# A graph kernel's last rows and its output: blends in PSUM, row weights by ScalarE, output by chunks

## The diff under test

The change concerns last_rows and what follows it.

- Units below alone (in_place) are blended into PSUM, over their own cosines, and weigh multiplies from there with adj into SBUF. PE's cosines of unit u wait for the weighing of u-2 instead of its blend. On DVE weigh(u) follows blend(u) directly; before it was weigh(u-1). Later units are as before.
- hot of a row is one tensor_tensor from an iota in PSUM, without edge weights. The 14 gathered tiles of the row are multiplied by their weights on ACT, in four parts placed between the row's units. ACT waits for the gather; PE's row sum waits for ACT.
- The plan has five units per row instead of six and eight more calls ahead of the first row; alone becomes 256.
- The partial l_o has one PSUM bank instead of two (the iota takes the other), and kept stands before the blend in its event.
- For the last 14 visits, after every second one, an output step for a chunk is added: PE turns seven tiles of sums_t, DVE computes the sum and the layer norm of 896 nodes, ACT the root, SP stores. The turn-back and the last block run only in the branch for the general path.

The diff, cut to its core:

```diff
-            OWN = 6
+            OWN = 5
+            PARTS = ((0, 4), (4, 8), (8, 11), (11, 14))
...
             plan.append(("hot", 0))
+            some(8, 0)
             for r in range(n_rows):
                 if r + 1 < n_rows:
                     plan.append(("hot", r + 1))
-                some(OWN - 1, r)
+                for j in range(len(PARTS)):
+                    some(1, r)
+                    plan.append(("wt", r, j))
                 plan.append(("sum", r))
-                some(1, r)
+                some(OWN - len(PARTS), r)
                 plan.append(("add", r))
...
+            final = {visits[first_visit + 2 * c + 1][2] + LAG + 1: c for c in range(NCH)}
+            planned, plan, waiting = plan, [], []
+            for event in planned:
+                plan.append(event)
+                if waiting and event[0] == "unit":
+                    plan += waiting.pop(0)
+                if event[0] == "unit" and event[1] in final:
+                    c = final[event[1]]
+                    plan += [("out", c, "turn"), ("out", c, "ln")]
+                    waiting = [[("out", c, "std")], [("out", c, "ln2"), ("out", c, "store")]]
...
-                ps_o = [psum(f"l_o{k}", [P, 512], s4) for k in range(2)]
+                ps_o = psum("l_o", [P, 512], s4)
+                ps_iota = psum("l_iota", [P, 512], s4)
...
+                def in_place(u):
+                    return u < alone
+
                 def weigh(eng, u):
                     eng.wait_ge(s_blend, u + 1)
                     eng.wait_ge(s_adj[u % NA], 16 * (u // NA + 1))
-                    eng.tensor_tensor(con[u % CB], con[u % CB], adj_b[u % NA], ALU.mult).then_inc(s_con[count[u][0]], 1)
+                    if in_place(u) and u >= CB:
+                        eng.wait_ge(s_prod, u - CB + 1)
+                    eng.tensor_tensor(con[u % CB], ps_c[u % 2][:, :, 0:SB] if in_place(u) else con[u % CB], adj_b[u % NA], ALU.mult).then_inc(s_con[count[u][0]], 1)
...
+                        elif event[0] == "out" and event[2] == "store":
+                            c = event[1]
+                            sp.wait_ge(s_ready, c + 1)
+                            full = (c + 1) * CH if c < NCH - 1 else NT - 1
+                            sp.dma_start(out[c * CH * P:full * P, :].rearrange("(i p) f -> p i f", p=P), ready[c % 2][:, 0:full - c * CH, :]).then_inc(s_out[c % 2], 16)
...
                         if u >= 2:
-                            pe.wait_ge(s_blend, u - 1)
+                            if in_place(u - 2):
+                                weighed(pe, u - 2)
+                            else:
+                                pe.wait_ge(s_blend, u - 1)
...
-                        if u == lo and k >= 2:
-                            pe.wait_ge(s_o_free, k - 1)
+                        if u == lo and k >= 1:
+                            pe.wait_ge(s_o_free, k)
...
-                        pe.wait_ge(s_got[r % RB], (r // RB + 1) * JT * 16).then_inc(s_idx_free[r % RB], 1)
+                        pe.wait_ge(s_wm, r + 1)
...
+                        elif event[0] == "out" and event[2] == "turn":
+                            c = event[1]
+                            pe.wait_ge(s_o_free, first_visit + 2 * c + 2)
+                            pe.wait_ge(s_uk, 2 * NCH)
+                            if c:
+                                pe.wait_ge(s_ovar, c)
+                            for j in range(CH):
+                                last = pe.matmul(ps_h[:, j * F:(j + 1) * F], out_t[:, (c * CH + j) * P:(c * CH + j + 1) * P], eye2[:, :], start=True, stop=True)
+                            last.then_inc(s_oback, 1)
...
+                        elif event[0] == "wt":
+                            r, j = event[1:]
+                            if j == 0:
+                                act.wait_ge(s_got[r % RB], (r // RB + 1) * JT * 16)
+                                if r + RB < n_rows:
+                                    indices(r + RB)
+                            for k in range(*PARTS[j]):
+                                at = (first_row + r) * JT + k
+                                last = act.activation(rows[:, r % RB, k, :], rows[:, r % RB, k, :], ACT.Copy, scale=edge[:, A_W, at:at + 1])
+                            if j == len(PARTS) - 1:
+                                last.then_inc(s_wm, 1)
...
-                        for j in range(JT):
-                            at = (first_row + r) * JT + j
-                            last = dve.tensor_scalar(hot[:, r % 2, j, :], iota_f[:, 0:WIN], edge[:, A_REL, at:at + 1], edge[:, A_W, at:at + 1], ALU.is_equal, ALU.mult)
-                        last.then_inc(s_hot, 1)
+                        at = (first_row + r) * JT
+                        dve.tensor_tensor(hot[:, r % 2, :, :], ps_iota[:, 0:WIN].rearrange("p (o c) -> p o c", o=1).to_broadcast([P, JT, WIN]),
+                                          edge[:, A_REL, at:at + JT].rearrange("p (k o) -> p k o", o=1).to_broadcast([P, JT, WIN]), ALU.is_equal).then_inc(s_hot, 1)
...
+                    def result(c):
+                        i = tiles(c)
+                        link(dve.scalar_tensor_tensor(t2[:, :, :], skip[:, i, :], coeff[:, 7:8], x_sb[:, i, :], ALU.mult, ALU.add))
+                        dve.wait_ge(s_oback, c + 1)
+                        link(dve.scalar_tensor_tensor(t1[:, :, :], ps_h[:, 0:CH * F].rearrange("p (c f) -> p c f", f=F), gain[:, 0:1], t2[:, :, :], ALU.mult, ALU.add))
+                        centre(i, s_ovar)
+
+                    def result2(c):
+                        i = tiles(c)
+                        dve.wait_ge(s_ostd, c + 1)
+                        if c >= 2:
+                            dve.wait_ge(s_out[c % 2], 16 * (c // 2))
+                        link(dve.reciprocal(mom[:, 1, i], mom[:, 2, i]))
+                        dve.tensor_tensor(ready[c % 2], t1[:, :, :], spread(mom[:, 1, i], F), ALU.mult).then_inc(s_ready, 1)
```

More of the change, by code:

```diff
@@ L1045, in last_rows @@
                 xt = both[0:F, :]
+                ready = [both[:, q * CH * F:(q + 1) * CH * F].rearrange("p (c f) -> p c f", f=F) for q in range(2)]
                 out_t = sums_t
@@ L1063, in last_rows @@
                 s_whg = [ls(f"whg{c}") for c in range(NCH)]
+                s_oback, s_ovar, s_ostd, s_ready, s_gain = (ls(n) for n in ("oback", "ovar", "ostd", "ready", "gain"))
+                s_out = [ls(f"out{q}") for q in range(2)]
                 s_zero, s_wz, s_tab, s_min, s_minT, v = (ls(n) for n in ("zero", "wz", "tab", "min", "minT", "v"))
@@ L1266, in _ @@
                                     act.activation(unit_g[h * F:(h + 1) * F, p, :], unit_t[h * F:(h + 1) * F, bass.ds(at, STRIP)], ACT.Copy).then_inc(s_win, 1)
+                        elif event[0] == "out" and event[2] == "std":
+                            c = event[1]
+                            act.wait_ge(s_ovar, c + 1)
+                            act.activation(mom[:, 2, tiles(c)], mom[:, 1, tiles(c)], ACT.Sqrt).then_inc(s_ostd, 1)
                 @block.vector
@@ L1285, in kept @@
                             dve.wait_ge(s_o_free, again[k][-1] + 1)
[L1286 removed]
+                            dve.tensor_tensor(part, part, ps_o[:, 0:SB], ALU.add).then_inc(s_o_free, 1)
                         else:
[L1288 removed]
+                            dve.tensor_copy(part, ps_o[:, 0:SB]).then_inc(s_o_free, 1)
                     def weights(r):
@@ L1350, in _ @@
                             u = event[1]
-                            if u < len(units):
-                                blend(u)
-                            if 1 <= u <= len(units) and count[u - 1][0] == 0:
-                                weigh(dve, u - 1)
                             for k, (b, lo, hi) in enumerate(visits):
@@ L1357, in _ @@
                                     kept(k)
+                            if u < len(units):
+                                blend(u)
+                                if in_place(u):
+                                    weigh(dve, u)
+                            if 1 <= u <= len(units) and not in_place(u - 1) and count[u - 1][0] == 0:
+                                weigh(dve, u - 1)
                         elif event[0] == "hot":
@@ L1584, in build @@
             normalise()
-        with nc.If(flag(1) == 0):
-            turn_back("dense", sums_t, P, eye2[:, :], True)
-        with nc.Else():
+        with nc.If(flag(1) > 0):
             with scope() as s16, nc.Block() as block:
@@ new lines, in build, with _, link @@
+            with scope() as s14, nc.Block() as block:
+                nbuf = [sb(f"fin{k}", [P, NT, F], F32, s14) for k in range(2)]
+                v, s_var, s_std = sem("v_n2"), sem("s_var2"), sem("s_std2")
+                s_fin, s_out = sem("s_fin"), sem("s_out")
+                @block.sync
+                def _(sp):
+                    sp.wait_ge(s_fin, 1)
```

(15 more changed lines are left out.)

126 lines of the change are left out of this document (39 added, 87 removed).

## What the kernel has to compute

```python
edge_index = jnp.stack([src, dst])
x = _layernorm(x + _L0_gnn_ref(x, edge_weight, src, dst, edge_type_5, ...))    # two typed attention convolutions
x = _layernorm(x + _L1_gnn_ref(x, edge_index, edge_weight, edge_weight_n2, ...))
# _L1_gnn_ref:
Wh = h @ W + b
sim = dot(Wh[row], Wh[col]) / max(|Wh[row]| * |Wh[col]|, EPS)
base = adj_v * softplus(deg_coeff[0] * deg_v + deg_coeff[1]) * (row != col)
prop_pos = segment_sum((base * relu(sim))[:, None] * Wh[col], row)
prop_neg = segment_sum((base * -relu(-sim))[:, None] * Wh[col], row)
return scale * (coeff[0] * prop_pos + coeff[1] * prop_neg + coeff[2] * Wh)
```

## Where the time went without the edit

| What | Value |
|---|---|
| Median of 3 runs | 4801.52 us (4799.81 to 4803.82) |
| The profiled execution | 4794.28 us |
| Its span, from first to last instruction | 4792.6 us |
| Mean granted TensorE clock in it | 0.827 of full speed |
| PE, DVE, ACT, POOL busy | 3187.0, 3208.5, 1384.8, 3339.1 us |

### One profiled run, no edit

How to read it: one execution, slowest core, us unless ns; L and a number is a source line. 1 busy time by engine, 2 the same in 40 slices (tenths; PEclk the granted TensorE clock), 3 DMA queues, 4 the chain that set the end, 5 groups by cost and what they waited for, 6 DMA issues and landing times. The chain is left out here.

```text
span 4792.6 us, 63834 instructions
## 1 busy us (share of the span) xinstructions
PE 3187.0 (66%) x16141; PEld 1906.6 (40%) x16141; DVE 3208.5 (67%) x5876; ACT 1384.8 (29%) x2465; POOL 3339.1 (70%) x3216
## 2 busy tenths in 40 slices
PE   2667777777777777775555555554678767487795
PEld 2344445445545544543343444443323232222222
DVE  4676776767776677775555555554588777487686
ACT  2422232323232323233322122222233222132352
POOL 0277777777777777773577777775777777777573
PEclk6798888988888898887777777776688879688897
DMA  1233332323332333232222222223356545255583
GB/s 52 98 94 93 94 98 85 102 85 100 92 99 89 96 94 96 90 98 85 91 80 71 65 78 71 71 71 102 89 157 172 149 120 153 75 166 155 159 245 108
DMA packets 355069, 502.09 MB, mean 105 GB/s; under 512 B 92892, under 2 KB 214749, under 8 KB 354574
## 3 DMA queue, kind: packets, MB, share of 16 engines
q1 hardware_dynamic: 251453, 394.51, 25.4%
q0 software_dynamic: 100352, 102.96, 10.1%
q10 hardware_dynamic: 2896, 0.59, 0.1%
HBM read 290.63 MB, written 207.16 MB: 104 GB/s over the span
## 5 line engine op out<-in xcount | busy, mean ns | idle before, releaser
L809 POOL DMA_INDIRECT frows<-messages,fidx x2352 | 2277.5, 968 | 848.5 <-issue 669.3
L889 PE MATMUL fps_b<-hot_key,hot_lo 128*128 128x343 f32 x3136 | 1233.8, 502 | 407.1 <-PEq L70 403.3
L948 DVE TENSOR_TENSOR strip<-strip,fps_b 128x343 f32 x1568 | 787.0, 502 | 541.7 <-DVEq L70 516.5
L1091 POOL DMA_INDIRECT lrows<-messages,lidx x784 | 879.2, 1121 | 271.2 <-issue 223.7
L879 PE MATMUL fps_sum<-hot,frows 128*64 128x80 f32 x4704 | 551.1, 301 | 601.9 <-PEq L70 601.9
L824 ACT ACTIVATE turned<-fps_t 128x512 f32<-128x512 f32 (+1 forms) x754 | 431.6, 572 | 1741.2 <-ACTq L70 1738.8
L889 PEld LDWEIGHTS fps_b<-hot_key,hot_lo 128*128 128x128 f32 x3136 | 541.6, 206 | 728.8 <-issue 679.1
L879 PEld LDWEIGHTS fps_sum<-hot,frows 128*64 128x64 f32 x4704 | 521.9, 194 | 693.0 <-issue 693.0
L918 DVE TENSOR_SCALAR hot_key<-iota_f,edge 128x343 f32<-128x343 f32 x1574 | 750.9, 477 | 0.1
L1236 ACT ACTIVATE pos<-l_c,coeff 128x896 f32<-128x896 f32 x392 | 394.6, 1007 | 725.2 <-PE l_c L1140 725.2
L1140 PE MATMUL l_c<-unit_t,unit_g 64*128 64x448 f32 x1568 | 460.9, 667 | 148.5 <-DVE acc L1278 89.1
(11 more groups left out here) (186 smaller groups left out, 1741.7 us busy)
## 6 DMA issues: line engine op xcount, KB each, us to landing
adj<-turned SPq DMA_DIRECT2D x696, 256.0 KB
edge<-adj SPq DMA_DIRECT2D x294, 448.0 KB
adj_x<-adj SPq DMA_DIRECT2D x98, 448.0 KB
frows<-messages,fidx POOLq DMA_INDIRECT x2352, 2.4
messages<-msg SPq DMA_DIRECT2D x14, 1120.0 KB, 4.6
lrows<-messages,lidx POOLq DMA_INDIRECT x784
adj<-turned SPq DMA_DIRECT2D x58, 64.0 KB
wh_g<-wh_rows SPq DMA_DIRECT2D x56, 32.0 KB, 1.7
```

The lines of the kernel that those rows point to most:

```text
L809: pool.indirect_dma_start(rows[:, q, k, :], None, tab_l[l].ap(), bass.IndirectOffsetOnAxis(ap=idx[:, q, k:k + 1], axis=0)).then_inc(s_got[ ...
L889: pe.matmul(ps_b[n % KB][:, 0:NT * TWIN], hot_lo[:, s % 2, k, :], hot_key[:, n % KB, :], start=True, stop=True).then_inc(s_b, 1)
L948: dve.tensor_tensor(part, part, ps_b[n % KB][:, 0:NT * TWIN].rearrange("p (h w) -> p h w", w=TWIN), ALU.add).then_inc(v, 1)
L1091: pool.indirect_dma_start(rows[:, q, k, :], None, tab_l[1].ap(), bass.IndirectOffsetOnAxis(ap=idx[:, q, k:k + 1], axis=0)).then_inc(s_got[ ...
```

## Forecast, written ahead of the run

POOL's unbroken gather issue was taken to pace the rows, PE the units alone. Changes of -94 (rows, moved units), +58 (stalls, output) and -55 us (tail) sum to -91: 4709 us forecast, range 4662 to 4765.

## Measured

New time over old: 0.9878, so faster.

The changed kernel takes 4747.1 us (median of 4 runs, 4738.9 to 4751.1), the kernel before on the same chip 4802.7 us: ratio 0.9878, 95% interval 0.9858 to 0.9899. The forecast was 4709 us, range 4662 to 4765. The sign and the range held, but only 56 of the 94 us came. The profiled execution has a span of 4736.4 us, 56 less than before, so its trace can be set against the sum step by step.

The account below looks back on a forecast made before the run.

Parts of the forecast that it names:

- Gather: Row part, POOL: with one weighing input in PSUM, requests fall from 1121 to about 950 ns; POOL ends 128 us earlier.
- Rival 3: Row part: a weighing stretches requests wherever its input lies, so the kernel is 35 us slower, 4837 us; chance 0.04.
- Row work: DVE, ACT and PE consuming gathered rows: 16.5 us a row, last add at 4345 us instead of 4466.5, 121 us gained.
- Thirteen rows in ... new about 3618: Early row part: the add thirteen rows in, at 3644.8 us before, was expected at about 3618 us.
- The 245 ns: Row part, ACT: assumed time of one 128x64 weight scaling, taken between 72 and 308 ns; 3.4 us per row.
- Rival 1: Row part: consumers pace the rows above 17 us; at 17.5 us a row the kernel takes 4749 us; chance 0.17.
- Fifteen units: Units 256 to 270 leave the row part and run after it: 27 of the 121 us gained are given back.
- Single bank: Dense steps alone: one PSUM bank for the partial stalls PE 1.2 or 2.3 us alternately, over 12 + 1 visits.
- Output: Output steps between dense steps: DVE pays 6.1 us per chunk; with the partial's stalls 58 us lost, bounds 20 and 85.
- Tail: From the last copy to the end: 15 us instead of 69.8, bounds 12 and 21; 55 us gained.

## Afterwards

### Why the prediction was right in sign and 38 us too large in gain

*Gather.* Right in cause and size. The weighing with both inputs in SBUF stretched the requests and accounts for 130 of their 141 us of excess: 948 ns forecast as about 950, and the two single edits give 956 ns with the weighing in PSUM and 1035 with it in SBUF. Rival 3 is out, and so is tensor_scalar, which stayed in the 956. The Trainium skill, "SBUF — State Buffer", section "Who interferes with whom", says that a VectorE instruction with two SBUF inputs contends with a GpSimd instruction that reads SBUF. These traces agree for POOL's weighings (2.50 us instead of 0.68, last section). The same section reports tensor_tensor as not seen to stall descriptor generation. There the measurement differs, and it decides: 241 requests were lengthened by 538 ns in the mean.

*Row work.* The steady pace was right: 43 rows in 4366.1 - 3641.8 = 724 us, forecast 720. The failed step is "Thirteen rows in ... new about 3618": it was 3641.8, 24 us later, 4 of them the later first request, and this makes the 21 us by which the last add missed 4345. The working took the earlier rows as lighter by their DVE work. Three things come out of the runs instead, each counted from POOL's first request and at the 13th row; they overlap, so they don't add, and the same row part in two kernels differs by 2 us (301.5 and 303.6). The chains: with the fourth at one step a unit the add comes 7 us earlier (294.9 for 301.5). ACT's scalings and the row sum's wait for the last of them: 16 us. The single bank, whose stalls the sum had only in the units without rows: 8 us. The rows at the 11th show the second. PE waits 4.88 us for the last three scalings, which stand behind a chain's eight copies and a pos; POOL gets the buffer only after the add.

```profile
3596.95 3.19 ACT L1320 ACTIVATE unit_g<-unit_t 64x128 f32 x8 [0.42 <-ACT unit_t L1275]
3601.06 0.81 ACT L1293 ACTIVATE lrows<-lrows,edge 128x64 f32<-128x64 f32 x3
3602.02 3.76 PE L1203 MATMUL l_sum<-lhot,lrows 128*64 128x80 f32 x28 [4.88 <-ACT lrows L1293]
3609.65 1.05 ACT L1293 ACTIVATE lrows<-lrows,edge 128x64 f32<-128x64 f32 x4
3610.03 0.22 DVE L1364 TENSOR_TENSOR sums_t<-sums_t,l_sum 64x80 f32 x1
```

The size of the scaling was near. One lasts 336 ns, but in a row they overlap: four take 1.05 us, and the group is busy 208.6 us, 3.7 us a row for the 3.4 forecast. The 245 ns was a choice between 72 and 308 that fell well. So the step did not fail by the price of a scaling: it left out that in the early rows PE waits for the last of them. The sum had no wait of POOL in it; it waited 22 us. (Rival 1's price, 43 rows at 1.0 us more, is 43 us and not 46; nothing hangs on it.)

*Fifteen units.* From the last add to the first unit over all rows 63.7 us, forecast 59.

*Single bank.* Right in the units without rows: 25 to 26 us without outputs, forecast 13 stalls of 1.2 and 2.3 us, 23 us. Its cost in the rows was in no term.

*Output.* Forecast 58 with the stalls, measured 66. Most of the DVE chain is as forecast (0.68 and 0.62 us per instruction, rows in the last section), but two instructions per output are longer beside POOL's weighings, 3.4 us together and 20 in the six, which no step had. That the sum missed by only 8 us is in part luck: costs overlapped that it had added, for two banks take 14 us off, not 26. What sets the pace of the stretch with outputs is not settled: less DVE work (3 us) and a turn ahead (nothing) hardly change it.

*Tail.* 16.2 for 15. The order of the instructions is the forecast one: early add, 14 records of turning in 1.77 us, add from PSUM, store.

```profile
4720.15 0.68 DVE L1400 SCALAR_TENSOR_TENSOR t<-skip,coeff,x_sb 128x448 f32<-128x448 f32 x1
4720.29 1.77 PE L1261 MATMUL l_h<-eye,sums_t 128*128 128x64 f32 x14 [0.73 <-DVE sums_t L1347]
4722.10 0.68 DVE L1402 SCALAR_TENSOR_TENSOR t<-l_h,gain,t 128x448 f32<-128x448 f32 x1 [1.28 <-PE l_h L1261]
4727.78 0.38 SPq L1159 DMA_DIRECT2D out<-both  x1
```

### What to carry to other kernels

An engine that issues transfers without a break can be slowed by what another engine does beside it: compare the mean of one request with and without that neighbour before blaming the issue itself. Freeing it pays in full only when the next limit is moved as well; here the move into PSUM alone gave 32 us, and leaving it out of the whole change cost 48, leaving out the single one-hot instruction 91. Work moved from an idle tail into a full stretch can cost what it saves (41 to 53 us against 53 here); measure it in the kernel without other stalls too. And when work moves to an engine that has room, look at what stands ahead of it in that engine's order: here the work was priced well, and PE's wait for it in the early rows was not in the sum.

### What the runs showed of the hardware

The lengthening works in both directions. In the dense stretch DVE's instructions with two inputs in SBUF are longer when they begin while POOL has a weighing under way. The timeline of the changed kernel, then its groups in the dense stretch:

```profile
4460.60 2.86 POOL L1107 TENSOR_TENSOR acc<-acc,edge 128x896 f32<-128x896 f32 x1 [0.84 <-DVE acc L1337]
4461.44 2.50 DVE L1400 SCALAR_TENSOR_TENSOR t<-skip,coeff,x_sb 128x448 f32<-128x448 f32 x1
```

```profile
L1400 DVE SCALAR_TENSOR_TENSOR t<-skip,coeff,x_sb 128x448 f32<-128x448 f32 x7 | 15.7, 2240 | 0.0
L1411 DVE TENSOR_TENSOR both<-t,mom 128x448 f32<-128x448 f32 x6 | 13.0, 2161 | 0.9
L1402 DVE SCALAR_TENSOR_TENSOR t<-l_h,gain,t 128x448 f32<-128x448 f32 x6 | 4.1, 683 | 0.9
L1372 DVE TENSOR_TENSOR t<-t,mom 128x448 f32<-128x448 f32 x6 | 3.7, 625 | 0.9
```

L1400 ends 0.48 us after POOL's weighing; it lasts 2.50 us in each of the six outputs of this stretch and 0.68 in the tail, where POOL is idle. L1411 takes 2.16 us and 0.62 there. In all these cases the duration is what was left of POOL's weighing at the start, plus 0.48 us: 2.02 us left give 2.50, 1.68 give 2.16, and with the old row part 0.43 give 0.91 and 0.63 give 1.12. L1372 has two SBUF inputs and L1402 one, and both are short here because POOL has nothing to weigh by then. That one input in PSUM is enough is shown by the blends: 85 of the 117 from 4430 us on begin inside a weighing of POOL, and these take 1.147 us like the others. And a DVE instruction with two SBUF inputs that begins first is not lengthened: DVE's 59 weighings, each with one of POOL's beginning inside it, take 1.08 us.

A request is lengthened only if it begins inside the DVE instruction (538 ns in the mean against 15 when the instruction begins later). What in a request's first part waits, no run here shows.
